# Fourteen of a group's seventeen value tiles as split products, sums of the last two groups moved, linear weights added on VectorE

## The diff under test

- `SPLIT_TILES` becomes tiles 3 to 16 (14 of 17). With the conditions in `splits` the program has 89 split tiles instead of 51: 12 instead of 7 in group 0, 14 instead of 8 in groups 1 to 5, 7 instead of 4 in group 6.
- To find the room, `o_hi` and `o_lo` are `e_hi[0]` and `e_lo`; there are 24 plain and 22 split value slots instead of 26 and 14.
- The output weights' high and low quarters are made in steps 10 to 13 instead of 8 to 11 (groups 0 to 5), those of the last group in steps 6 to 9 of group 6; the transposes of the last batch of keys go from step 9 to 10.
- The row sums of groups 6 and 7 come behind the first output product; those of group 7 in two halves, added on VectorE. VectorE's last two sums of exponentials and two residual additions of group 6 come behind `o_lo` of group 7.
- The linear weights are loaded during the last group, VectorE adds the adapters' product right from PSUM, and their high and low parts are made a step earlier in the second block.

```diff
-SPLIT_TILES = (3, 5, 7, 9, 11, 13, 15, 16)
-VALUE_SLOTS, SPLIT_SLOTS = 26, 14
+SPLIT_TILES = tuple(range(3, TILES))
+VALUE_SLOTS, SPLIT_SLOTS = 24, 22
...
-        o_hi = asb("o_hi", [P, SW], F32R)
-        o_lo = asb("o_lo", [P, SW], F32R)
+        o_hi, o_lo = e_hi[0], e_lo
...
-        sums_bank = shift_bank[:, 0:HPG]
+        def sums_bank(g):
+            return (bank[4] if g == GROUPS - 2 else shift_bank)[:, 0:2 * HPG]
...
-            own = {4: 2, 8: 3, 9: 4}
+            own = {4: 2, 8: 3, 10: 4}
...
-                return (g, j - 8) if 8 <= j < 12 else None
+                return (g, j - 10) if 10 <= j < 14 else None
...
+            sp.wait_ge(pv_done, (GROUPS - 1) * TILES + 2)
+            sp.wait_ge(sum_ok, (GROUPS - 1) * SUMS + 1)
+            sp.dma_start(lw[:, :, :], ffn_w).then_inc(lw_in, 16)
...
-                if t == MG - 2:
-                    linear_weights()
-                if t == MG - 1:
+                if t == MG - 2:
                     linear_lo()
...
@@ exps_lo (VectorE) @@
                 if k > 1:
                     dve.wait_ge(pv_done, split_tile(k - 1) + 1)
+                if g and split_tile(k - 1) // TILES < g:
+                    dve.wait_ge(wo_done, HPG * g)
                 lo_part(e_lo[:, :], pe_in[:, j, :], e_hi[k % 2][:, :], e_lo_ok)
...
@@ group (VectorE) @@
-                        for k in range(POOL_SUMS_LAST + 2, TILES):
+                        for k in range(POOL_SUMS_LAST + 2, TILES - 2):
                             exps_summed(k)
...
                 if last:
+                    for k in range(TILES - 2, TILES):
+                        exps_summed(k)
+                    added(g - 1, 2)
+                    added(g - 1, 3)
                     inverse_sums(g)
...
+            def linear_weights(c):
+                dve.wait_ge(lora_done, c + 1)
+                dve.wait_ge(lw_in, 16)
+                nc.vector.tensor_tensor(lw[:, c, :], lw[:, c, :], lora_bank(c)[:, :], ALU.add).then_inc(lw_ok, 1)
...
@@ group (TensorE) @@
-                        if j == TILES - 1:
+                        if j == TILES - 1 and g < GROUPS - 2:
                             row_sums(g)
...
                 if g == GROUPS - 2:
                     projected(g, 0)
+                    row_sums(g)
...
                 if g >= 0 and g != GROUPS - 2:
                     projected(g, 0)
+                if g == GROUPS - 1:
+                    row_sums(g)
                 if g >= 0:
                     projected(g, 1)
```

More of the change, by code:

```diff
@@ L123, in perceiver_program @@
         qt_lo = [asb(f"qt_lo{n}", [P, SW], F32R) for n in range(2)]
-        q_junk = asb("q_junk", [P, HPG, HD], mybir.dt.bfloat16)
         q_tmp = asb("q_tmp", [P, HPG, HD])
-        o_hi = asb("o_hi", [P, SW], F32R)
-        o_lo = asb("o_lo", [P, SW], F32R)
+        o_hi, o_lo = e_hi[0], e_lo
         top = asb("top", [P, SW])
@@ L140, in perceiver_program @@
         w_in = [sb(f"w_in{n}", [P, DC, BLK]) for n in range(8)]
+        lw = sb("lw", [P, DC, DM])
         xnt = sb("xnt", [P, DC, Q])
@@ L169, in perceiver_program @@
         xd = [sb(f"xd{n}", [P, GW]) for n in range(2)]
-        lw = sb("lw", [P, DC, DM])
         lbias = sb("lbias", [P, DM])
@@ L279, in perceiver_program @@
         lora_done = sem("lora_done")
-        lw_out = sem("lw_out")
+        lw_in = sem("lw_in")
         lw_ok = sem("lw_ok")
@@ L291, in perceiver_program @@
             BIG += [("x", t), ("gate", t)] if t < MG else []
-            BIG += [("linear", 0)] if t == MG - 2 else []
             BIG += [("out", t - 3)] if t >= 3 else []
@@ L427, in wo_quarter_at, with last_wo @@
             if g < GROUPS - 2:
-                return (g, j - 8) if 8 <= j < 12 else None
+                return (g, j - 10) if 10 <= j < 14 else None
             if 1 <= j < 5:
                 return g, j - 1
[L431 to L435, removed]
+            return (g + 1, j - 6) if 6 <= j < 10 else None
+        half_weights = "p c k -> p (c k)"
+        def last_wo(both, qt):
+            return [both[:, 0, 0:2, :].rearrange(half_weights), both[:, 0, 2:4, :].rearrange(half_weights), qt[0][:, :],
+                    both[:, 1, 0:2, :].rearrange(half_weights)]
         def wo_parts(g):
-            return (last_wo_hi, last_wo_lo) if g == GROUPS - 1 else (wx_hi, wx_lo)
+            if g == GROUPS - 1:
+                return last_wo(wkv_hi_both, qt_hi), last_wo(wkv_lo_both, qt_lo)
+            return [wx_hi[:, k, :] for k in range(HPG)], [wx_lo[:, k, :] for k in range(HPG)]
         def big_buffer(kind, k):
@@ L515, in _ @@
             sources = {"bc": lambda k: w_xbc[MG + k], "x": lambda k: w_xbc[k], "gate": lambda k: w_gate[k],
-                       "out": lambda k: w_out[k], "linear": lambda k: ffn_w}
+                       "out": lambda k: w_out[k]}
             def load_big(m):
@@ L568, in lo_quarter @@
                 pool.wait_ge(hi_ok, p * 4 + k + 1)
-                part = nc.gpsimd.tensor_tensor(lo[:, k, :], wx_raw[:, k, :], hi[:, k, :], ALU.subtract)
+                part = nc.gpsimd.tensor_tensor(lo, wx_raw[:, k, :], hi, ALU.subtract)
                 if k == 3:
@@ L612, in _ @@
             for k in range(4):
-                lo_quarter(wq_hi_ok, 0, k, wx_hi, wx_lo, wq_ok)
+                lo_quarter(wq_hi_ok, 0, k, wx_hi[:, k, :], wx_lo[:, k, :], wq_ok)
             key_roots(0)
@@ L620, in _ @@
             for k in range(4):
-                lo_quarter(wq_hi_ok, 1, k, wx_hi, wx_lo, wq_ok)
+                lo_quarter(wq_hi_ok, 1, k, wx_hi[:, k, :], wx_lo[:, k, :], wq_ok)
             for B in (3, 4):
@@ L627, in group @@
                 for j in range(TILES):
-                    if more and g >= 0 and j in (0, 5, 9, 10):
-                        key_roots((g + 1) * KT_BATCHES + {0: 1, 5: 2, 9: 3, 10: 4}[j])
+                    if more and g >= 0 and j in (0, 5, 9, 11):
+                        key_roots((g + 1) * KT_BATCHES + {0: 1, 5: 2, 9: 3, 11: 4}[j])
                     if more2 and j == 15:
@@ L634, in group @@
                     if more2 and g >= 0 and j in WQ_STEPS:
-                        lo_quarter(wq_hi_ok, g + 2, WQ_STEPS.index(j), wx_hi, wx_lo, wq_ok)
+                        k = WQ_STEPS.index(j)
+                        lo_quarter(wq_hi_ok, g + 2, k, wx_hi[:, k, :], wx_lo[:, k, :], wq_ok)
                     if more2 and g >= 0 and j in (5, 6):
@@ L641, in group @@
                         p, k = wo_quarter_at(g, j)
-                        lo_quarter(wo_hi_ok, p, k, *wo_parts(p), wo_ok)
+                        hi, lo = wo_parts(p)
+                        lo_quarter(wo_hi_ok, p, k, hi[k], lo[k], wo_ok)
             for g in range(-1, GROUPS):
@@ L691, in gate_lo @@
                         .then_inc(wg_lo_ok, 1)
[L693 to L698, removed]
             def linear_lo():
@@ L756, in queries_squares @@
                 for h in range(HPG):
-                    last = nc.scalar.activation(q_junk[:, h, :], small_bank[:, h * HD:(h + 1) * HD], ACT.Square, scale=HD ** -0.5,
+                    last = nc.scalar.activation(q_tmp[:, h, :], small_bank[:, h * HD:(h + 1) * HD], ACT.Square, scale=HD ** -0.5,
                                                 accum_out=q_ms[:, h:h + 1])
@@ L794, in exps @@
                         act.wait_ge(pv_done, split_tile(k - 2) + 1)
+                    if g and split_tile(k - 1) // TILES < g or k > 2 and split_tile(k - 2) // TILES < g:
+                        act.wait_ge(wo_done, HPG * g)
                     hi_part(e_hi[k % 2][:, :], pe_in[:, j, :], e_hi_ok)
@@ L799, in hi_quarter @@
                     act.wait_ge(wx_in, 16 * (loads + 1))
-                hi_part(hi[:, k, :], wx_raw[:, k, :], done)
+                hi_part(hi, wx_raw[:, k, :], done)
             def kv_weights_hi(p):
@@ L831, in _ @@
                 if j in FIRST_WQ_STEPS:
-                    hi_quarter(0, FIRST_WQ_STEPS.index(j), wx_hi, wq_hi_ok, 0)
+                    k = FIRST_WQ_STEPS.index(j)
+                    hi_quarter(0, k, wx_hi[:, k, :], wq_hi_ok, 0)
                 if j == 10:
@@ L835, in _ @@
                 if 13 <= j < 17:
-                    hi_quarter(1, j - 13, wx_hi, wq_hi_ok, wx_loads_before_wq(1))
+                    hi_quarter(1, j - 13, wx_hi[:, j - 13, :], wq_hi_ok, wx_loads_before_wq(1))
             def group(g):
@@ L851, in group @@
                                 act.wait_ge(wo_done, HPG * g)
-                        hi_quarter(g + 2, WQ_STEPS.index(j), wx_hi, wq_hi_ok, wx_loads_before_wq(g + 2))
+                        k = WQ_STEPS.index(j)
+                        hi_quarter(g + 2, k, wx_hi[:, k, :], wq_hi_ok, wx_loads_before_wq(g + 2))
                     if more2 and g >= 0 and j == 5:
@@ L862, in group @@
                         p, k = wo_quarter_at(g, j)
-                        if p == GROUPS - 1 and k % 2 == 0:
-                            act.wait_ge(kv_done, (GROUPS - 1 + k // 2) * TILES)
+                        if p == GROUPS - 1 and k in (0, 3):
```

(57 more changed lines are left out.)

## The program it belongs to

```python
x = x + xattn(layernorm(x), ctx)      # q, k with an RMS norm; softmax(q k / sqrt(128)) v; then Wo
x = x + mamba(layernorm(x))           # hidden 4096, 8 groups of 512
x = x + ffn(layernorm(x))             # x W^T + bias, plus (x A^T) B^T where the adapter is on

# xattn, the part that matters here
kv = concatenate([context, latents])              # 2176 rows = 17 tiles of 128
scores = einsum('bhgqd,bhkd->bhgqk', qg, k) * scale
out = einsum('bhgqk,bhkd->bhgqd', softmax(scores), v)
x + out.reshape(b, q, heads * head_dim) @ Wo
```

## The kernel as it stood

| | before |
|---|---|
| time, median of three | 656.79 us |
| profiled execution: its own time | 659.74 us |
| profiled execution: span | 658.0 us |
| TensorE busy | 630.5 us (96%) |
| VectorE busy | 451.8 us (69%) |
| ScalarE busy | 431.5 us (66%) |
| GpSimd busy | 422.6 us (64%) |
| granted TensorE clock, mean | 0.989 |
| chain that ended last: TensorE | 70% |
| chain that ended last: VectorE, GpSimd, issue, ScalarE | 9%, 8%, 6%, 5% |

### One profiled run, no edit

One profiled execution on the slowest core, in us unless ns is written; L12 is line 12 of the kernel. 1 busy time (PEld: TensorE's weight loads), 2 busy tenths in 40 slices (PEclk: granted clock), 3 DMA queues, 4 the chain that ended last, 5 costly groups with the idle time before them and its releaser, 6 DMA issues.

```text
span 658.0 us, 11558 instructions
## 1 busy us (share of the span) xinstructions
PE 630.5 (96%) x3727; PEld 519.0 (79%) x3727; DVE 451.8 (69%) x998; ACT 431.5 (66%) x925; POOL 422.6 (64%) x392
## 2 busy tenths in 40 slices
PE   7898899999999999999999999999988999999986
PEld 7887778888888888888888888888654798888853
DVE  4544687686768677866866786677767589756632
ACT  4665478656856784876578477747743589777650
POOL 0661079739837983886498378829935269987760
PEclk9999999999999999999999999999978899999999
DMA  9511002102010210111020101101191486466100
GB/s 299 186 53 46 0 1 98 65 2 86 11 66 1 97 66 1 64 33 65 1 97 17 48 2 65 65 2 64 60 423 61 194 311 243 173 249 253 67 1 16
DMA packets 14587, 60.07 MB, mean 91 GB/s; under 512 B 2112, under 2 KB 6976, under 8 KB 8640
## 3 DMA queue, kind: packets, MB, share of 16 engines
q1 hardware_dynamic: 14528, 59.34, 24.5%
HBM read 59.07 MB, written 0.26 MB: 90 GB/s over the span
## 4 chain that ended last, share of the span: by engine, by line
PE 70%; DVE 9%; POOL 8%; issue 6%; ACT 5%; DMA 1%; SPq 0%; DVEq 0%; ACTq 0%; POOLq 0%
PE bank L1329 16%; PE bank L1331 16%; PE bank L1330 16%; PE bank L1439 7%; POOL xn L609 5%; PE bank L1544 4%; PE bank L1594 3%; DVE cacc L1244 2%; PE bank L1392 2%; DVE top L1054 2%; PE bank L1657 1%; PE bank L1453 1%; DVE pe_in L1070 1%; DMA pe_in<-in_ctx_t 1%; ACT cacc L915 1%
## 5 line engine op out<-in xcount | busy, mean ns | idle before, releaser
L609 POOL TENSOR_TENSOR xn<-xn,pe_in 128x512 f32<-128x512 f32 x114 | 153.9, 1350 | 8.6 <-ACT pe_in L789 3.9
L1329 PE MATMUL bank<-wkv_hi,kv_hi 128*128 128x256 f32 x544 | 155.2, 285 | 4.2 <-DVE junk L1027 2.4
L783 ACT ACTIVATE pe_in<-bank,k_rs 128x512 f32<-128x512 f32 x136 | 93.3, 686 | 93.3 <-DVE top L1054 76.8
L1331 PE MATMUL bank<-wkv_hi,kv_lo 128*128 128x256 f32 x544 | 153.7, 283 | 0.0
L1330 PE MATMUL bank<-wkv_lo,kv_hi 128*128 128x256 f32 x544 | 153.5, 282 | 0.0
L1329 PEld LDWEIGHTS bank<-wkv_hi,kv_hi 128*128 128x128 f32 x544 | 103.2, 190 | 9.6 <-DVE junk L1027 3.1
L1054 DVE SCALAR_TENSOR_TENSOR top<-bank,k_rs,top 128x512 f32<-128x512 f32 x128 | 95.5, 746 | 19.4 <-PE bank L1331 17.3
L569 POOL TENSOR_TENSOR wx_lo<-wx_raw,wx_hi 128x512 fp32r<-128x512 f32 x60 | 80.6, 1344 | 41.4 <-ACT wx_hi L728 40.6
L1330 PEld LDWEIGHTS bank<-wkv_lo,kv_hi 128*128 128x128 f32 x544 | 103.3, 190 | 4.7
L1331 PEld LDWEIGHTS bank<-wkv_hi,kv_lo 128*128 128x128 f32 x544 | 103.3, 190 | 0.0
L789 ACT ACTIVATE pe_in<-pe_in 128x512 f32<-128x512 f32 x136 | 85.9, 635 | 21.4 <-DVE pe_in L1070 21.4
(11 more groups left out here) (191 smaller groups left out, 1286.0 us busy)
## 6 DMA issues: line engine op xcount, KB each, us to landing
w_in<-in_w_xbc SPq DMA_DIRECT2D x12, 1024.0 KB, 6.9
wx_raw<-in_wq SPq DMA_DIRECT2D x8, 1024.0 KB, 4.9
wx_raw<-in_wo SPq DMA_DIRECT2D x8, 1024.0 KB, 4.8
w_in<-in_w_gate SPq DMA_DIRECT2D x8, 1024.0 KB, 5.2
w_in<-in_w_out SPq DMA_DIRECT2D x8, 1024.0 KB, 6.0
wkv_raw<-in_wkv SPq DMA_DIRECT2D x8, 512.0 KB, 3.5
pe_in<-in_ctx_t SPq DMA_DIRECT2D x7, 512.0 KB, 9.0
gate<-in_norm_w SPq DMA_DIRECT2D x1, 2048.0 KB, 6.7
```

The lines of the kernel that those rows point to most:

```text
L609: nc.gpsimd.tensor_tensor(xn[:, :], before, pe_in[:, j, :], ALU.add).then_inc(sum_ok, 1)
L783: nc.scalar.activation(pe_in[:, j, :], score_bank(n)[:, :], ACT.Copy, scale=k_rs[g % 2][:, j:j + 1])\
L1329: nc.tensor.matmul(dst, a_hi, b_hi, start=start, stop=False)
L1331: return nc.tensor.matmul(dst, a_lo, b_hi, start=False, stop=stop)
```

## Timing with the edit

Slower: a run takes 0.74% more time than it did.

| | before | after |
|---|---|---|
| time, median | 656.88 us (656.16 to 658.47) | 662.32 us (661.09 to 664.0) |
| profiled execution: its own time | 659.74 us | 662.32 us |
| profiled execution: span | 658.0 us | 660.6 us |
| TensorE, VectorE busy | 630.5, 451.8 us | 627.4, 496.3 us |
| ScalarE, GpSimd busy | 431.5, 422.6 us | 454.5, 435.0 us |

The ratio of after to before is 1.0074 (95% interval 1.0054 to 1.0093): the change made the kernel slower by 0.74%. TensorE's busy time fell by 3 us and the kernel takes 5 us more.

What follows compares the result with a forecast made beforehand. TensorE was taken to bound the attention. 656.8 - 6.1 (split tiles) + 5 (stall) - 4 (behind group 6) - 2.5 (behind group 7) - 0.5 (second block) = 648.7 us; predicted 649 us, range 640 to 657.

Steps and rivals of the forecast that it cites:

- What shortens TensorE's own work there shortens the kernel, as long as VectorE keeps up.: Attention, steady state: TensorE, busy 59.82 of 60.00 us per group, sets the time; VectorE rises to about 52 of 59.
- A split tile takes TensorE 0.16 us less than a plain one.: Attention products: 0.70 us split against 0.86 us plain; 38 more split tiles remove 6.1 us.
- 0.9 us of stall a group at tile 10, for the one buffer of `e_lo`.: Tile 10 and behind it: each e_lo waits for the previous tile's product; about 5 us lost in all.
- The ends.: Moved sums save 4 us behind group 6 and 2.5 behind group 7; moved linear weights save 0.5 in the second block.
- The strongest rival named: Attention: VectorE delays TensorE 0.3 us on 89 split tiles, 27 us less 13 gained, giving 670 us; slower had chance 0.10.

## Looking back

### Why the prediction was wrong

The forecast was 649 us (640 to 657), faster; measured were 662.3 us, slower by 0.74%. The main cause: GpSimd's sum of the exponentials came 1.06 us too late at the end of each of groups 0 to 4 and about 0.8 us at the end of group 5, and TensorE, left idle for that time, soon after ran 3.41 us at half clock in four of the six.

- **"What shortens TensorE's own work there shortens the kernel, as long as VectorE keeps up."** This step failed. The forecast counted what the split tiles add on VectorE and ScalarE, and put a price on waits for `e_lo` only. GpSimd, 41.9 us busy of 60, got no term, although the change moves four of its subtractions from steps 8 to 11 into steps 10 to 13, just ahead of the sum that TensorE waits for. Two things together used up GpSimd's 1.75 us to spare. The late placement left it idle for 3.03 us at step 10 and then with 15.7 us of work without a gap. And it ran slower beside the added subtractions on VectorE: the same 38 instructions of a group took 41.55 us with eight split tiles and 44.70 us with fourteen, the output weights in steps 8 to 11 both times. With the weights put back to steps 8 to 11 the kernel took 650.21 us; with the old eight split tiles put back instead, 650.18 us. Each half alone left the sum early, by 0.72 and 1.46 us; both made it late. The four subtractions took 5.19 us with neither half of the change, 6.10 with the split tiles alone, 5.63 with the late steps alone and 7.05 with both: moved late, they fall beside the added work of VectorE. The Trainium skill says in "GPSIMD Engine Reference", section "Specifications", that GpSimd's SBUF interfaces are shared with VectorE and contended by VectorE instructions with two SBUF inputs. The traces agree: in the changed kernel GpSimd's subtraction took a mean of 1501 ns against 1344 before, and VectorE's `e_lo`, which has two such inputs, took 0.68 us beside an idle GpSimd (at 238.60) and 1.62 us in one place beside a busy one (at 243.34), while VectorE's subtraction `pe_in<-pe_in,bank`, with one input in PSUM, kept its mean (675 ns, 677 before).
- **The clock.** The sum had no term for it in groups 0 to 5. A group with the drop took 61.84 us, the next one without it 60.33: about 1.5 us each, four times in the profiled execution. With four small products put into the idle time, so that TensorE was not idle while GpSimd was just as late, no drop was left in groups 0 to 5 of the profiled execution and the kernel took 657.4 us, 4.9 us less.
- **A split tile takes TensorE 0.16 us less than a plain one.** Right in size. With tile 10 plain and the weights in steps 8 to 11 a group took 58.50 us against 59.32 us with eight split tiles: 0.82 us for five tiles.
- **0.9 us of stall a group at tile 10, for the one buffer of `e_lo`.** The mechanism was right. With the weights in steps 8 to 11, making tile 10 plain shortened the period from 59.14 to 58.50 us, so its stall cost 0.64 + 0.16 = 0.8 us a group. That stall alone eats the gain of the other five added tiles: placed well, fourteen split tiles (650.21 us) were no faster than eight (650.02 us), and thirteen took 647.3 us.
- **The ends.** Forecast were gains of 4 us behind group 6, 2.5 us behind group 7 and 0.5 us in the second block; the stretch from the row sums of group 5 to the first value product of group 7 gave 3.2 us, the one from there to the second block 2.9, the second block 2.2. These come from a trace of before that took 2.9 us more than its median, so they are high. With the ends, the linear weights and the key transposes alone changed the kernel took 650.02 us, 7.0 us less than before; about 2 us of that are groups 0 to 5, whose period fell from 59.66 to 59.32 us, so the ends are worth about 5 us where 7 were forecast. Part of these 5 us is the clock: the profiled execution of before had 13.7 us at half clock at the two ends, and with the ends alone changed the mean granted clock was 0.997 to 1.0 where before it was 0.990 to 0.992.
- **The strongest rival named was a wait of TensorE for VectorE on nearly every split tile, and 670 us.** It did not come: TensorE waited for `e_lo` 3.1 us in the whole changed kernel. The loss came from an engine that neither the sum nor the rival had named.

By the trace for one group without the drop: 59.66 before, less 0.96 for six tiles, less 0.34 that the key transposes in step 10 and the rest give (59.32 against 59.66), plus 0.8 at tile 10, plus 1.06 at the row sums, is 60.22 us; measured were 60.33.

### What to carry to other kernels

An engine that is 70% busy can still be the one that ends a stage: ask of each engine when its last piece of work before a joint lands and how much it has to spare, not how full it is, and do that for every engine whose order the change touches. Two edits that cost nothing by themselves can both draw on the same slack, so take them in one at a time. A wait of a microsecond at such a joint may cost more behind it, through TensorE's clock, than it costs itself.

### What the runs showed of the hardware

- An idle microsecond in a stream of matmuls, with one-column products behind it, brought TensorE to half clock for 3.41 us in four of six places in the profiled execution (1.5 us each), and not in the other two with the same or nearly the same gap (1.06 and about 0.8 us). With the gap filled there was none in six places. What part the one-column products have in it no run tells. The five executions of the changed kernel, by mean granted clock: 0.991, 0.989, 0.989, 0.987, 0.985; their times: 661.09, 661.63, 662.32, 663.0, 664.0 us. 3.41 us at half clock lower the mean of 660 us by 0.0026; by this estimate the five executions had between three and six drops each, and the number of drops carries the spread. The Trainium skill, in "TensorE: Matmul & The Clock Gate", section "Why this matters for your kernels", warns of idle gaps between bursts of matmuls, but only of gaps longer than these. The traces differ from it in this, and the measurement decides: here a gap of 1.06 us, with the row sums behind it, was enough for the drop in four places.
- A small fp32 product of 128x128 has two records in the trace: nine products took 2.0 us, four about 1.0 us.
- GpSimd's subtraction of 128x512 took either 1.28 to 1.31 us (21 of the 40 between 149 and 436 us in the changed kernel) or 1.73 to 1.80 us (19), and nothing in between. All 19 slow ones started while VectorE's two-input `e_lo` ran. Where the `e_lo` started within the subtraction, the subtraction kept its 1.3 us and the `e_lo` took 1.07 to 1.73 us instead of 0.68. It looks as if the later of the two waits for the earlier one; that it was waiting, and not slower work, the traces don't show.
